# Differences and unpaired scores behind the adjacency's addition, 444 key pairs, a third bank of 494 columns

**Profile.** The page is one execution under the profiler, slowest core; times in us unless marked ns, Lnnn a source line. Parts: engine busy times, 40 slices in busy tenths (PEclk is TensorE's granted clock), DMA queues, the critical chain, the costliest instruction groups (busy, mean ns, idle before and its releaser), DMA issues. The chain is left out here.

```text
span 399.3 us, 12268 instructions; the slowest of 8 cores (398.6 to 399.3 us)
## 1 busy us (share of the span) xinstructions
PE 387.1 (97%) x4616; PEld 203.8 (51%) x4616; DVE 376.6 (94%) x937; ACT 368.0 (92%) x637; POOL 329.6 (83%) x279
## 2 busy tenths in 40 slices
PE   7989999999999999999999999999999999999996
PEld 3665835554454544555455545454445454545453
DVE  7897999899999999999999999999999999999774
ACT  6968897799999999999999999999999999998872
POOL 5020565699999999999999999999999999999991
PEclk9999999999999999999999999999999999999999
DMA  6999437401010101010101010101010101010100
GB/s 186 276 347 323 113 86 160 95 18 40 14 42 12 40 13 40 11 40 12 41 12 40 13 41 14 40 13 40 13 40 13 40 13 42 18 42 14 32 2 10
DMA packets 25480, 23.94 MB, mean 60 GB/s; under 512 B 18735, under 2 KB 21977, under 8 KB 24910
## 3 DMA queue, kind: packets, MB, share of 16 engines
q1 hardware_dynamic: 25422, 23.16, 22.1%
HBM read 19.55 MB, written 3.51 MB: 58 GB/s over the span
## 5 line engine op out<-in xcount | busy, mean ns | idle before, releaser
L623 POOL TENSOR_TENSOR ring<-ring,adj_sb 124x698 f32<-124x698 f32 x176 | 295.8, 1686 | 14.7 <-ACT ring L819 6.9
L819 ACT ACTIVATE ring<-t_ps 124x842 f32<-124x842 f32 (+1 forms) x176 | 146.8, 834 | 0.3 <-PE t_ps L1379 0.2
L1394 PE MATMUL o_ps<-ring,v_sb 124*9 124x339 f32 (+4 forms) x1408 | 133.1, 450 | 1.1 <-DVE o_sb L1100 0.5
L1209 PE MATMUL s_ps<-k_ops,q_ops 63*64 63x422 f16 (+3 forms) x684 | 127.6, 438 | 0.6 <-DVE part_max L1072 0.5
L1063 DVE TENSOR_REDUCE part_max<-s_ps 128x1 f32<-128x510 f32 (+1 forms) x171 | 114.3, 669 | 1.2 <-PE s_ps L1209 0.9
L1363 PE MATMUL t_ps<-q_ops,k_ops 64*64 64x512 f16 (+1 forms) x880 | 114.7, 418 | 0.7 <-DMA q_ops<-neg_max 0.2
L1072 DVE CUSTOM_DVE_ANT_0 diff<-s_ps,diff 128x422 f32<-128x422 f32 (+1 forms) x171 | 101.5, 593 | 1.2 <-ACT diff L763 0.7
L763 ACT ACTIVATE diff<-s_ps 128x422 f32<-128x422 f32 (+1 forms) x171 | 90.3, 528 | 6.0 <-PE s_ps L1209 3.1
L1209 PEld LDWEIGHTS s_ps<-pair_ops,q_ops 63*64 63x64 f16 x342 | 31.7, 182 | 92.4 <-issue 82.9
L1209 PE MATMUL s_ps<-pair_ops,q_ops 63*64 63x422 f16 (+1 forms) x342 | 76.5, 444 | 0.5 <-ACT diff L763 0.4
L1363 PEld LDWEIGHTS t_ps<-q_ops,k_ops 64*64 64x64 f16 x880 | 53.7, 189 | 30.6 <-ACT ring L819 17.5
(11 more groups left out here) (216 smaller groups left out, 316.6 us busy)
## 6 DMA issues: line engine op xcount, KB each, us to landing
adj_sb<-in_adj_t SPq DMA_DIRECT2D x2, 2708.0 KB, 22.9
k_ops<-k_split SPq DMA_DIRECT2D x68, 42.3 KB, 1.9
q_ops<-q_split SPq DMA_DIRECT2D x32, 84.6 KB, 2.4
adj_sb<-in_adj_t SPq DMA_DIRECT2D x1, 2031.0 KB, 33.3
ring<-in_wqk SPq DMA_DIRECT2D x1, 1024.0 KB, 18.8
ring<-in_adj_mine SPq DMA_DIRECT2D x1, 1001.0 KB, 9.6
v_sb<-v_rows SPq DMA_DIRECT2D x17, 47.6 KB
o_cols<-o_sb SPq DMA_DIRECT2D x45, 11.9 KB
```

The source lines that it names most:

```text
L623: tt(probs[t][A, cols], probs[t][A, cols], adj[A, t, cols], ALU.mult).then_inc(pool_probs, 1)
L819: nc.scalar.activation(probs[i][A, first:EDGES[2]], pair_ps[A, first:EDGES[2]], ACT.Exp, scale=SCALE).then_inc(exp_done, 1)
L1209: ins = mm(out[side:side + SCORE_ROWS, :], keys[:, side:side + SCORE_ROWS], moving, start=True, stop=True)
L1394: ins = mm(o_ps[32 * c:32 * c + VROW, at:at + w], v_sb[b][0:ROWS, t * VROW:(t + 1) * VROW], probs[t][0:ROWS, c0:c0 + w], start=t == 0, sto ...
```

**Old kernel.**

| | before |
|---|---|
| median of 3 runs | 401.51 us (401.11 to 401.55) |
| profiled execution | 401.05 us |
| its span | 399.3 us (cores 398.6 to 399.3) |
| TensorE busy | 387.1 us, 97% |
| VectorE busy | 376.6 us, 94% |
| ScalarE busy | 368.0 us, 92% |
| GpSimd busy | 329.6 us, 83% |

**Computes.**

```python
q = (x @ Wq.T).reshape(d, n, h)          # d = 128 channels, n = 1354 nodes, h = 8
k = (x @ Wk.T).reshape(d, n, h)
v = (x @ Wv.T).reshape(d, n, h)
a = jnp.einsum('dnh,dmh->dnm', q, k) * scale
a = a + spatial_encoding + edge_encoding  # both are adj
a = jax.nn.softmax(a, axis=2)
out = jnp.einsum('dnm,dmh->dnh', a, v)
return out.reshape(n, h * d) @ Wo.T
```

**Patch.** There are 444 pairs in place of 422, so 466 unpaired keys in place of 510. The third bank has 494 columns in place of 512, so the second has 348 and GpSimd 716. On TensorE the differences and unpaired scores of the tile ahead are issued right behind the addition of the adjacency, in place of behind the weighted sums. On VectorE the join of a head's maxima is issued one product later.

```diff
--- before.py
+++ after.py
@@ -63,12 +63,13 @@
 BANK = 512
 
 
-PAIRS = 422
+PAIRS = 444
 LEAD_PAIRS = BANK
 
 
 POOLW_LAST = 420
-EDGES = (0, BANK, N - BANK, N)
+THIRD = 494
+EDGES = (0, BANK, N - THIRD, N)
 ADDED = 144
 LOWEST_ADDED = -60000.0
 ADDED_AT = EDGES[2] - ADDED
@@ -1164,14 +1165,15 @@
                     ahead, pairs, before = after_tile(h, i), pairs_beside(h, i), tile_before(h, i)
                     if before:
                         third_product(*before)
+                        maxed = pairs_beside(*before)
+                        if maxed and maxed[1] == TILES - 1:
+                            join_parts(maxed[0])
                     if i == (LAG if h < HEADS else LAST_LAG) - 1:
                         copy_sums(h - 1)
                     if ahead:
                         single_maximum(*ahead)
                     if pairs:
                         pair_maximum(*pairs)
-                        if pairs[1] == TILES - 1:
-                            join_parts(pairs[0])
                     if (h, i) == (HEADS, TILES - 1):
                         side_product(h, i)
                     k = (h - 1) * TILES + i - QUIET
@@ -1478,14 +1480,14 @@
                 for i in range(TILES):
                     ahead, pairs = after_tile(h, i), pairs_beside(h, i)
                     add_adjacency(h, i)
+                    if ahead:
+                        diff_scores(*ahead)
+                        single_scores(*ahead)
                     finish_sums((h - 1) * TILES + i - QUIET)
                     for tile in sums_beside(h, i):
                         weighted_sum(*tile)
                     if h == 1 and 1 <= i <= len(EXTRA_SUMS):
                         extra_sum(i - 1)
-                    if ahead:
-                        diff_scores(*ahead)
-                        single_scores(*ahead)
                     shifted_third(h, i, 2)
                     if pairs:
                         even_scores(*pairs)
```

**Forecast.** VectorE bounds the kernel before, GpSimd the one after, at 0.31 + 11 x 1.73 = 19.35 us a head; about 0.15 us a head over some 14 heads gains 2.1 us, giving 399.4 us, between 397.4 and 401.8.

**Outcome.** New time over old: 1.0151, so slower.

The kernel after takes 407.47 us (median of 5 runs, 407.22 to 407.77) beside 401.48 us before (5 runs, 401.11 to 401.55): 1.0151 times as long, 95% interval 1.0139 to 1.0163. It is slower by 6.0 us. The profiled execution spans 405.9 us on its slowest core, where it was 399.3 us.

A forecast was written before the change was run, and what follows sets the result against it.

The forecast's parts named there:

- strongest way to a slower time: TensorE's queue, tile with the copy of sums: unpaired scores wait for VectorE's maximum; 0.3 us a head, 404 us; slower 0.16.
- VectorE alone sets the pace, the others follow: Main stretch: VectorE runs without idle time, 1.71 us a tile, 19.51 us a head; ScalarE, TensorE and GpSimd follow.
- ScalarE isn't the limit: ScalarE, main stretch: it follows VectorE, so mending its 6.0 us of waits ahead of the relu counts nothing.
- The sizes gain 2.1 us, with GpSimd as the new limit: Main stretch: VectorE has 40 columns fewer, GpSimd 18 more and becomes the limit; about 0.15 us a head gained.
- The columns' prices: About 1 ns a column on VectorE, tile to 1.67 us; 2.42 ns on GpSimd, 716 columns in 1.73 us.
- The later join saves a little: VectorE's head: a little less than about 19.0 us if the later join no longer waits for the last maximum.
- The earlier differences mend the relu's waits, worth nothing: ScalarE ahead of the relu: earlier differences mend waits of 6.0 us in all, counted as no gain.

**Why the prediction was wrong.**

**The measured outcome and its cause.** The kernel went from 401.5 to 407.5 us. The main cause is the new place of the unpaired scores in TensorE's in-order queue. They have one bank, so they wait until VectorE has taken the maximum of the scores before; standing ahead of the weighted sums and the third bank, they make those wait too. It shows most in the tile in which VectorE copies a head's sums ahead of that maximum: the step from one exponential to the next is 2.34 us there, beside 1.70 and 1.77 us. With only the copy moved behind the maximum this step was 2.01 us and the kernel took 402.1 us, so 5.3 of the 6.0 us hang on that one tile a head. With the order alone, at the old sizes and with the join in its old place, it took 415.6 us; with the new sizes alone, in the old order, 401.35 us.

**What the prediction weighed as the other side.** It described this wait, in this tile, as its strongest way to a slower time, priced it at 0.3 us a head, and gave slower a chance of 0.16. Its 404 us come out only if these 0.3 us are added to the forecast (399.4 + 14 x 0.3 = 403.6); taken beyond the gain, as it says, they would end at 405.7 us. The mechanism was right and the size too small: the long tile costs about 0.6 us (2.34 - 1.735), and the head became 0.36 us longer, from 19.57 to 19.93 us. The forecast itself, 399.4 us, counted nothing for it. That step failed. The trace of before allowed an estimate, in the tile with the copy:

```profile
220.62 0.50 DVE L1100 COPY o_sb<-o_ps 128x339 f32<-128x339 f32 x1
...
221.03 0.68 DVE L1063 TENSOR_REDUCE part_max<-s_ps 128x1 f32<-128x510 f32 x1
...
221.22 0.76 PE L1394 MATMUL o_ps<-ring,v_sb 124*9 124x339 f32 x8
...
221.91 0.48 PE L1209 MATMUL s_ps<-k_ops,q_ops 63*64 63x510 f16 x2
```

The unpaired scores start at 221.91 and were to go ahead of the weighted sums of 221.22, 0.69 us earlier. The maximum that they must wait for ends at 221.03 + 0.68 = 221.71: a wait of about 0.5 us, by these rows, where there had been none.

**VectorE alone sets the pace, the others follow.** VectorE was the limit, but only just. With 40 columns fewer on VectorE and nothing else changed, the kernel took 398.8 us, a gain of 2.6 us, where 11 x 1.67 + 0.70 = 19.1 us a head would have given 6. Close under VectorE's 19.5 us a head runs a round of ScalarE and TensorE at 19.3 us: exponential, scores, addition, weighted sums, differences, relu, third exponential, 3.49 us for two tiles. The statement that ScalarE isn't the limit did not follow this round. Its busy share in the main stretch gave a hint: from 110 to 200 us of the trace before, ScalarE was busy 89.5 of 90 us, as VectorE was. The Trainium skill ("Perfetto Trace Analysis", section "Identifying the Most-Contended Engine") says to optimise first the engine with the highest occupancy. Among VectorE, ScalarE and GpSimd this was VectorE, with 94% of the whole span beside 92% and 83%, and relieving it did gain; the run puts the gain of these 40 columns at 2.6 us.

**The sizes gain 2.1 us, with GpSimd as the new limit.** This step failed too. The columns' prices came out: VectorE's tile fell from 1.71 to 1.67 us where work had piled up, and GpSimd's product rose from 1.686 to 1.725 us, forecast 1.73. (The 0.10 us given for the step from 510 to 422 columns is 0.09 us by the durations in the rows, 0.68 and 0.59, and sets two different operations side by side.) But the sizes alone took 401.35 us, 0.9998 of before, and GpSimd was not the limit in that run: it was busy 19.1 us of a head of 19.5 us. The same relief of VectorE was worth 2.6 us when nobody got more, so the columns that went to others took it back. The trace points to the round of ScalarE and TensorE: with the new sizes two of its tiles take 3.53 us in place of 3.49, about 0.2 us a head or 3 us in all (an estimate from 5.5 such pairs a head and 14 heads). ScalarE's exponential (834 to 847 ns) and relu (528 to 545 ns) are in it. No run gave the columns to one engine alone, so their shares stay open.

**The later join saves a little.** The join is VectorE's step that brings a head's maxima together; a DMA then carries them to TensorE's operands. Its later place does the reverse under the old order: with it the new sizes took 404.3 us, without it 401.35 us, and TensorE's matmuls then waited 2.9 us, 12 times, for that DMA. Under the new order, with the copy moved, it gained 1.2 us (402.1 against 403.3), since the earlier join delays the unpaired maximum, and with it the unpaired scores, once more in each head.

**The earlier differences mend the relu's waits, worth nothing.** Half right: these waits fell from 6.0 to 3.9 us. But of the 6.0 us only 1.9 lay between 110 and 350 us, where the heads run evenly, and there they fell to 0.2 us. Those of the third exponential, which now stands behind the unpaired scores, rose from 6.0 to 14.4 us in all, and from none to 6.8 us between 110 and 350 us.

**What to carry to other kernels.**

Before an instruction is moved forward in an in-order queue, write down what it waits for and everything that will then stand behind it, and look at the worst tile (a copy, a join), not at the usual one: a single buffer that had slack at the old place may have none at the new one. An engine without idle time shows the limit, not what relieving it is worth; for that, follow the loops that run through the other engines and see how closely they come behind. If the worth of a saving is in doubt, leave the work out on that engine alone and time that first.

**What was not expected of the hardware.**

Weighted sums in fp32 that follow 64x64 score products started later than those that follow the addition. After the change TensorE's weight loads for the sums sat idle for 34.3 us in all, 164 times and mostly 0.21 us, with no releaser that the profile shows; before it was 3.4 us, 15 times. From the differences to the sums it took 0.40 to 0.43 us, where from the differences to the third bank it had been 0.28 to 0.29 us. Behind the addition, in the kernel before, the same sums started after 0.22 us. The Trainium skill ("TensorEngine Tiling (Array Packing)", section "Key Properties") says that a change of the tiling mode drains TensorE. The traces fit that: in both orders the sums start 0.07 to 0.08 us ahead of the end that the profile gives for the products before them (after: 217.98 against 217.59 + 0.46 = 218.05; before: 217.60 against 217.38 + 0.29 = 217.67), so the longer step goes with the longer products, 444 to 466 columns in place of 144. These ends are modelled by the profile, and no run here varied the tiling alone, so the cause is not shown.
